# Prologue of a graph network kernel: relu rows of all blocks in one array, three buffers for the stored rows, another order of SyncE's transfers

### What is the reference?

```python
h = jnp.maximum(_layernorm(x, axis=-1), 0.0)        # x: 6250 nodes x 128, float32
# L0, over 206250 edges sorted by dst
theta = h[dst] - h[src]
w = jax.nn.sigmoid(jax.nn.relu(theta @ W1 + b1) @ W2 + b2)
agg = jax.ops.segment_sum(w * theta, dst, num_segments=n_nodes)
x = x + agg + indeg * (h @ W4 + b4)
h = jnp.maximum(_layernorm(x, axis=-1), 0.0)
# L1: two normalised graph convolutions (weights from edge_weight and degrees), layer norm after each
x = x + _L1_gnn_ref(h, edge_index, edge_weight, ...)
```

### What does the change do?

Relu rows go into H, which has a slice for each of the 13 blocks (block 0 takes the last slice, block 12 the first, where part of the edge list lies until it has been checked). `tst_a` and `pw3` get a third buffer each. SyncE loads the edge list after the stores of blocks 0 and 1 instead of before all of them, and stores h one block ahead instead of two; the stores of the bases and of the relative indices take other places. GpSimd makes the last block's second and third part, which VectorE made before. Loops of the prologue are written out. ScalarE waits for the edge check before block 8's rows. The diff, cut to its core:

```diff
-        stage_a = [stage, eqm[:, 0:TB, :]]
+        tst_a = [tst[0], tst[1], stage]
+        pw3 = [... for home in (oh[0], oh[1], rows[3])]
+        H_AT = [slice((NB - 1 - i) * TB, (NB - i) * TB) for i in range(NB)]
 # SyncE
             (loads of X in three parts)
-            sp.dma_start(dst_i, two(dst[0:EP])).then_inc(ld_edge, 16)
-            sp.dma_start(nxt_i, two(dst[1:EP + 1])).then_inc(ld_edge, 16)
-            (tail_i twice)
-            sp.dma_start(far_i, two(dst[FAR:FAR + FROWS * SP_E])).then_inc(ld_edge, 16)
             for b in range(2):
                 load_idx(b)
-            store_h(0, 0)
-            store_h(1, 1)
-            store_pair(0, first=True)   # h(i+2), window parts(i-1), p(i), for two blocks
-            store_pair(1)
-            store_pair(2)
-            (base_ready: base_d, fits_d; base_stored: base_all, slack)
-            store_pair(3)
-            (rel_made: relp_d, relr_d)
-            store_pair(4)
-            store_pair(NB // 2 - 1, ahead=1)
-            store_pair(NB // 2, blocks=1, ahead=0)
+            store_h(0)
+            for i in range(NB):
+                if i:
+                    store_window_parts(i - 1)
+                store_p(i)
+                if i + 1 < NB:
+                    store_h(i + 1)
+                if i == 1:
+                    load_ends()          # the five edge loads
+                if i == 5:
+                    (base_ready: base_d, fits_d)
+                if i == 7:
+                    (base_stored: base_all, slack)
+                if i == 9:
+                    (rel_made: relp_d, relr_d)
 # GpSimd
-                    wait_apart(pool, (s["pres_made"], i + 3), (win_stored[b], 16 * j + 16))
+                pool.wait_ge(s["pres_made"], i + 3)        # now for all 13 blocks
 # ahead of the first gather
+                pool.wait_ge(win_stored[2], 16 * ((NB - 2 + 2) // 3))
 # ScalarE
-                act.wait_ge(s["tr_done"], i + 1)
-                act.wait_ge(h_stored[b], 16 * j + 16)
-                    done = act.activation(stage_a[b][:, t, :], tile_of(X, i, t), ACT.Relu, ...)
+                    done = act.activation(H[:, H_AT[i], :][:, t, :], X[:, i * TB + t, :], ACT.Relu, ...)
+            act.wait_ge(base_ready, 1)       # ahead of pair 3
 # TensorE
-                    done = pe.transpose(psT_a[b][:, t, :], stage_a[b][:, t, :], ident[:, :])
+                    done = pe.transpose(psT_a[b][:, t, :], H[:, H_AT[i], :][:, t, :], ident[:, :])
 # VectorE, block i
-                    dve.wait_ge(p_stored[b], 16 * j + 16)
+                    if i > 2:
+                        dve.wait_ge(p_stored[i % 3], 16 * (i // 3))
-                    dve.wait_ge(win_stored[b], 16 * j + 16)
+                    if i > 2:
+                        dve.wait_ge(win_stored[i % 3], 16 * (i // 3))
-                    dve.wait_ge(s["pw_made"], i + 1)
+                    if i > 1:
+                        dve.wait_ge(s["pw_made"], i - 1)
 # VectorE, at the end
-            dve.tensor_copy(pw3[0][:, :, F:2 * F], pres[0][:, :, :]) ...
-            dve.tensor_tensor(pw3[0][:, :, 2 * F:3 * F], pres[0][:, :, :], pw3[0][:, :, F:2 * F], ALU.subtract) ...
```

More of the change, by code:

```diff
@@ L304, in build_program @@
         pres = [diff, gated]
-        pw3 = [oh[b][:, :, :].rearrange("p a b -> p (a b)").bitcast(BF16)[:, 0:TB * 3 * F]
-               .rearrange("p (t c) -> p t c", t=TB) for b in range(2)]
-        stage_a = [stage, eqm[:, 0:TB, :]]
+        tst_a = [tst[0], tst[1], stage]
+        pw3 = [home[:, :, :].rearrange("p a b -> p (a b)").bitcast(BF16)[:, 0:TB * 3 * F]
+               .rearrange("p (t c) -> p t c", t=TB) for home in (oh[0], oh[1], rows[3])]
+        H_AT = [slice((NB - 1 - i) * TB, (NB - i) * TB) for i in range(NB)]
         hT_a = [hT, eqm[:, TB:2 * TB, :]]
@@ L414, in build_program @@
         nodes = [
-            node_sems("a", "own stage_ready tr_done hT_ready p_mm q_mm pw1_made p_made pres_made q_out pool_own pw_made last_pw_made"),
+            node_sems("a", "own stage_ready tr_done hT_ready p_mm q_mm pw1_made p_made pres_made q_out pool_own pw_made"),
         ]
@@ L438, in build_program @@
         stat, sd, norm, rs = sem("stat"), sem("sd"), sem("norm"), sem("rs")
-        h_stored = [sem("h_stored0"), sem("h_stored1")]
-        p_stored = [sem("p_stored0"), sem("p_stored1")]
-        win_stored = [sem("win_stored0"), sem("win_stored1")]
+        h_stored = sem("h_stored")
+        p_stored = [sem(f"p_stored{b}") for b in range(3)]
+        win_stored = [sem(f"win_stored{b}") for b in range(3)]
         own_general = {1: [sel_made, sel_used, s_out, prep, *s_stored, *s_back, *res_stored[0:2]],
@@ L521, in _ @@
                 sp.dma_start(X[:, at, :], all_rows(x)[:, at, :]).then_inc(ld_x[part], 16)
-            sp.dma_start(dst_i, two(dst[0:EP])).then_inc(ld_edge, 16)
-            sp.dma_start(nxt_i, two(dst[1:EP + 1])).then_inc(ld_edge, 16)
-            sp.dma_start(tail_i[0:GROWS - 1, :], two(dst[0:EP])[1:GROWS, 0:P]).then_inc(ld_edge, 16)
-            sp.dma_start(tail_i[GROWS - 1:GROWS, :], dst[EP + 1 - P:EP + 1].rearrange("(a e) -> a e", a=1)).then_inc(ld_edge, 16)
-            sp.dma_start(far_i, two(dst[FAR:FAR + FROWS * SP_E])).then_inc(ld_edge, 16)
             for b in range(2):
@@ L533, in _ @@
             s = nodes[0]
[L535 to L551, removed]
@@ L553, in _ @@
-            store_h(0, 0)
-            store_h(1, 1)
-            store_pair(0, first=True)
-            store_pair(1)
-            store_pair(2)
[L559 to L563, removed]
@@ L564, in _ @@
-            sp.dma_start(slack[:, 0:GROWS], fits_d.rearrange("(a g) -> a g", a=1)).then_inc(base_back, 16)
-            store_pair(3)
-            sp.wait_ge(rel_made, 1)
-            sp.dma_start(two(relp_d), relp_all).then_inc(rel_stored, 16)
-            sp.dma_start(two(relr_d), relr_all).then_inc(rel_stored, 16)
-            store_pair(4)
-            store_pair(NB // 2 - 1, ahead=1)
-            store_pair(NB // 2, blocks=1, ahead=0)
-            for b in range(2):
-                sp.wait_ge(h_stored[b], 16 * ((NB + 1 - b) // 2 + 1))
-                sp.wait_ge(p_stored[b], 16 * ((NB + 1 - b) // 2 + 1))
+            uses_of = lambda b: (NB + 2 - b) // 3
@@ new lines, in load_ends @@
+            def load_ends():
+                sp.dma_start(dst_i, two(dst[0:EP])).then_inc(ld_edge, 16)
+                sp.dma_start(nxt_i, two(dst[1:EP + 1])).then_inc(ld_edge, 16)
+                sp.dma_start(tail_i[0:GROWS - 1, :], two(dst[0:EP])[1:GROWS, 0:P]).then_inc(ld_edge, 16)
+                sp.dma_start(tail_i[GROWS - 1:GROWS, :], dst[EP + 1 - P:EP + 1].rearrange("(a e) -> a e", a=1)).then_inc(ld_edge, 16)
+                sp.dma_start(far_i, two(dst[FAR:FAR + FROWS * SP_E])).then_inc(ld_edge, 16)
@@ new lines, in store_h, with store_p, store_window_parts @@
+            def store_h(i):
+                sp.wait_ge(s["stage_ready"], i + 1)
+                sp.dma_start(rows_of(table0, i)[:, :, F:2 * F], H[:, H_AT[i], :]).then_inc(h_stored, 16)
+            def store_p(i):
+                sp.wait_ge(s["p_made"], i + 1)
+                sp.dma_start(rows_of(table0, i)[:, :, 0:F], tst_a[i % 3][:, :, :]).then_inc(p_stored[i % 3], 16)
+            def store_window_parts(i):
+                sp.wait_ge(s["pw_made"], i + 1)
+                sp.dma_start(rows_of(pwin_d, i), pw3[i % 3]).then_inc(win_stored[i % 3], 16)
@@ new lines, in _ @@
+            store_h(0)
[8 more added lines that the diff above has]
+                if i == 5:
+                    sp.wait_ge(base_ready, 1)
+                    sp.dma_start(base_d.rearrange("(g e) -> g e", e=GPP), basef[:, :]).then_inc(base_stored, 16)
+                    sp.dma_start(fits_d.rearrange("(g e) -> g e", e=1), fits[:, :]).then_inc(base_stored, 16)
+                if i == 7:
+                    sp.wait_ge(base_stored, 32)
+                    sp.dma_start(base_all, base_d.partition_broadcast(P)).then_inc(base_back, 16)
+                    sp.dma_start(slack[:, 0:GROWS], fits_d.rearrange("(a g) -> a g", a=1)).then_inc(base_back, 16)
+                if i == 9:
+                    sp.wait_ge(rel_made, 1)
+                    sp.dma_start(two(relp_d), relp_all).then_inc(rel_stored, 16)
+                    sp.dma_start(two(relr_d), relr_all).then_inc(rel_stored, 16)
@@ L575, in _ @@
+            sp.wait_ge(h_stored, 16 * NB)
+            for b in range(3):
+                sp.wait_ge(p_stored[b], 16 * uses_of(b))
             sp.sem_inc(tables_ready[0], 1)
[L576 to L579, removed]
+            store_window_parts(NB - 1)
+            for b in range(3):
+                sp.wait_ge(win_stored[b], 16 * uses_of(b))
@@ L807, in _ @@
             s = nodes[0]
[L808 to L812, removed]
-                    wait_apart(pool, (s["pres_made"], i + 3), (win_stored[b], 16 * j + 16))
[L815 to L821, removed]
+            for i in range(NB):
+                pool.wait_ge(s["pres_made"], i + 3)
```

(37 more changed lines are left out.)

### Where does the old version spend its time?

The page is one execution under the profiler, slowest core; times in us unless marked ns, Lnnn a source line. Parts: engine busy times, 40 slices in busy tenths (PEclk is TensorE's granted clock), DMA queues, the critical chain, the costliest instruction groups (busy, mean ns, idle before and its releaser), DMA issues. The chain is left out here.

```text
span 3438.4 us, 79621 instructions
## 1 busy us (share of the span) xinstructions
PE 2899.5 (84%) x26341; PEld 2821.9 (82%) x26341; DVE 2558.9 (74%) x12749; ACT 1187.5 (35%) x3417; POOL 2371.0 (69%) x2461
## 2 busy tenths in 40 slices
PE   3476778888888888888888888789999999999999
PEld 3366668788888788887878788778999999999998
DVE  4444579999999999999999999889544443444443
ACT  3233445555555555555555555422100000000000
POOL 1477777777777777777777777536577773777774
PEclk7788899999999999999999999979999999999999
DMA  5566667777777777777777777633678777777776
GB/s 146 161 156 163 160 162 201 230 209 228 215 220 224 210 234 209 226 210 223 218 217 225 219 225 216 195 119 138 244 286 302 295 285 271 298 289 281 289 288 227
DMA packets 418836, 766.20 MB, mean 223 GB/s; under 512 B 158241, under 2 KB 296561, under 8 KB 408935
## 3 DMA queue, kind: packets, MB, share of 16 engines
q1 hardware_dynamic: 283052, 479.04, 40.6%
q0 software_dynamic: 104128, 267.61, 27.5%
q10 hardware_dynamic: 31248, 14.48, 1.6%
HBM read 602.46 MB, written 178.24 MB: 227 GB/s over the span
## 5 line engine op out<-in xcount | busy, mean ns | idle before, releaser
L851 POOL DMA_INDIRECT rows<-table,idx x1616 | 1559.2, 965 | 492.3 <-issue 472.8
L874 POOL DMA_INDIRECT V<-table,relr x792 | 768.5, 970 | 398.6 <-issue 226.0
L1234 PE MATMUL psA<-V,oh 128*128 128x131 f32 x3232 | 476.6, 292 | 208.0 <-ACT V L1010 206.3
L1234 PEld LDWEIGHTS psA<-V,oh 128*128 128x128 f32 x3232 | 418.5, 199 | 247.4 <-issue 148.6
L1221 PE MATMUL psE<-rows,neg 128*128 128x128 f32 x3232 | 469.0, 289 | 176.9 <-DMA rows<-table,idx 176.4
L1221 PEld LDWEIGHTS psE<-rows,neg 128*128 128x128 f32 x3232 | 405.5, 197 | 197.0 <-DMA rows<-table,idx 195.9
L1010 ACT ACTIVATE V<-rows,V 128x128 f32<-128x128 f32 x1616 | 516.8, 390 | 13.1
L1657 DVE SCALAR_TENSOR_TENSOR psE<-psE,v_w 128x128 f32<-128x128 f32 x1616 | 418.4, 317 | 65.3 <-PE psE L1221 64.2
L1005 ACT ACTIVATE V<-z,b2col 128x4 f32<-128x4 f32 x404 | 121.7, 301 | 917.5 <-DVE psE L1657 894.3
L1217 PE MATMUL psE<-pwin,ohT 128*128 128x128 bf16 x4848 | 348.4, 223 | 16.1 <-DMA pwin<-pwin_d 16.1
L1647 DVE TENSOR_SCALAR oh<-iota_row,relp 128x128 f32<-128x128 f32 x1616 | 346.2, 300 | 0.0
(11 more groups left out here) (203 smaller groups left out, 5108.3 us busy)
## 6 DMA issues: line engine op xcount, KB each, us to landing
A<-s_d SPq DMA_DIRECT2D x36, 3136.0 KB
H<-s_d SPq DMA_DIRECT2D x35, 3136.0 KB
relr<-relr_d SPq DMA_DIRECT2D x202, 256.0 KB
s_d<-A SPq DMA_DIRECT2D x57, 768.0 KB
s_d<-H SPq DMA_DIRECT2D x57, 768.0 KB
rows<-table,idx POOLq DMA_INDIRECT x1616
pwin<-pwin_d SPq DMA_DIRECT2D x202, 96.0 KB
s_d<-A SPq DMA_DIRECT2D x19, 832.0 KB
```

Source lines behind the costliest of these rows:

```text
L851: pool.indirect_dma_start(out=rows[u][:, j, :], out_offset=None, in_=tables[0], in_offset=bass.IndirectOffsetOnAxis(ap=idx[b][:, h * KU + ...
L874: pool.indirect_dma_start(out=g_slot[u][:, j, :], out_offset=None, in_=tables[n], in_offset=bass.IndirectOffsetOnAxis(ap=e_src[tile_no % 2 ...
L1234: pe.matmul(psA[b][:, 0:AW], oh[b][:, jj, :], V[b][:, jj, 0:AW], start=(jj == 0), stop=False)
```

### What were the times without the change?

| what | before |
|---|---|
| time, median of 3 runs (lowest to highest) | 3442.3 us (3441.94 to 3446.15) |
| the profiled execution's own time | 3440.38 us |
| its span in the profile | 3438.4 us |
| busy over the span: PE, DVE, ACT, GpSimd | 2899.5, 2558.9, 1187.5, 2371.0 us |
| VectorE busy in 0:20, 20:40, 40:60, 60:80, 80:100, 100:120, 120:140 us | 5.42, 1.98, 9.80, 17.05, 11.02, 5.55, 10.11 us |
| GB/s moved in the same stretches | 194, 169, 85, 178, 97, 148, 181 |
| busy share of the DMA engines in them | 0.89, 0.55, 0.29, 0.60, 0.34, 0.49, 0.61 |

### What did the forecast say?

It took a chain through the prologue's stores as the bound: 90 us of VectorE work, 8, 6 to 8 and 4 put the first gather at 107, 26 earlier; 3442.3 - 26 = 3416 us, 3403 to 3429 8 times in 10.

### Did it help?

Run time went down by 0.55%.

| | before | after |
|---|---|---|
| median (lowest to highest), 5 runs each on one chip | 3442.3 us (3437.34 to 3446.15) | 3423.6 us (3421.41 to 3426.17) |
| ratio, 95% interval | | 0.9945, 0.9931 to 0.9960 |
| the profiled execution's own time, its span | 3440.38, 3438.4 us | 3426.17, 3424.4 us |
| first relu row, first gather | 19.30, 133.14 us | 20.29, 110.77 us |
| last gather of the first pass starts | 2205.2 us | 2186.0 us |

The medians differ by 18.7 us. The profiled execution after the change is the slowest of its five and the one before lies 1.9 us under its median, so the two spans differ by less, 14.0 us.

A forecast was written before the change was run, and what follows sets the result against it.

The forecast's parts named there:

- ScalarE's stalls disappear: Prologue: ScalarE's three waits for stores of relu rows, 52.1 us, go; they overlap VectorE's 25.5 us for window parts.
- The edge loads' place: Prologue, SyncE's queue: edge loads moved behind the first stores hold up stores of blocks 1 and 2, costing VectorE 8 us.
- VectorE's own end: Prologue: without stalls VectorE's work, 20 us until the first rows and then about 70 us, would end near 90.
- The tail behind the indices: End of prologue: eight stores, about 2.6 MB, remain behind the relative indices' stores on SyncE's queue, costing 6 to 8 us more.
- the last landing: End of prologue: the last store lands some 4 us after VectorE's own work would end.
- The sum: Start of the first pass: the first gather comes at 107 instead of 133, 26 us earlier.
- Nothing later gives that back: After the first gather: the whole 26 us gain is kept to the kernel's end, giving 3416 us.
- the pass shifts with its first gather: Long first pass: with GpSimd's gathers 1559.2 us busy and 472.8 us of issue, it should shift rigidly with its start.
- The strongest way to the other side: Prologue's stores: the same megabytes in one row queue until the last land as late as before; 3444 us, no separate chance.
- The 2 us for straight-line code and GpSimd's last split: Prologue, in the case against a gain: straight-line code and the split that was once VectorE's add 2 us.

The follow-up runs named there:

- stored rows two deep: Changed kernel, but VectorE waits for the stores of block i - 2 of table rows and window parts; 3440.79 us, ratio 0.9980 to the kernel before.

### Why was the prediction nearly right, and which terms were mis-sized?

**Main cause.** The kernel went from 3442.3 to 3423.6 us because the deeper buffers let the prologue run on past stores that are held up in SyncE's queue. The first gather of the long first pass then starts at 110.77 instead of 133.14 us. With the buffers deep and the edge loads left ahead of the stores, where they had been, the kernel took 3421.73 us, 25.4 under the kernel before on its chip (its ratio's interval overlaps that of the full change): the loads' new place is not needed for any of it. With VectorE's table rows and window parts held to two blocks the kernel took 3440.79 us, only 6.3 us under the kernel before, and with the relu rows held to two blocks 3433.67, 13.5 under it. With both held to two blocks it took 3435.74 us, 7.8 under the kernel before on its chip. From the first relu row to the first gather the third buffers are worth 10.6 us and the relu array, with the order of its stores, 5.4 us, each taken out of the full change; with both held to two blocks that stretch is 13.8 us longer. The 10.6 and 13.8 us show in the medians too; the 5.4 us rest on one profile, since the interval of that kernel's ratio (0.9941 to 0.9974) overlaps that of the full change (0.9931 to 0.9960). The kernel before with only the edge loads moved took 3440.66 us, 2.9 under its own chip's 3443.53, and its stretch is 105.7 us, against 104.3 with both kinds of buffers held to two blocks. So the written-out loops, GpSimd's last split and SyncE's other order bring little as a sum, and none of them was run alone.

**ScalarE's stalls disappear: right, but their size misleads.** The prediction began with ScalarE's 52.1 us behind stores of relu rows, beside 25.5 us of VectorE's, and said that the two overlap. They do: the array that removed the 52.1 us is worth 5.4 us beside third buffers, while the buffers behind the 25.5 us are worth 10.6. The prediction named no price for ScalarE's new wait for the edge check; it lasted 18.10 us and cost VectorE 2.72.

**The edge loads' place: right that it moves a stall.** The prediction said that loads moved behind the first stores would hold up later ones, and put 8 us on it. It was 4.67 us at block 4 and 0.57 at block 5, 5.2 in all. Moved alone, in the kernel before, they turned a stall of 20.55 us into 1.60 at first and 11.42 later, with one of 13.26 for VectorE beside it, and brought 2.9 us of time.

**VectorE's own end: some 2 us too late.** It was put near 90 us without stalls. VectorE reached the last block at 91.40 us with 5.2 us of stalls behind it, and that block is 2.1 us of its work (three passes of 0.69 us), so without stalls it would have ended at about 88.3, an estimate.

**The tail behind the indices: mis-sized, and the largest miss.** The prediction put 6 to 8 us on the eight stores behind the relative indices (2432 KB by their sizes, where it said about 2.6 MB), and 4 us on the last landing. Behind the indices' stores one issue held SyncE for 7.53 us and the next ones for 0.92 to 2.31 us each. So the last table rows, written by 92.08, were issued at 105.99: 12.5 us after the 93.5 at which VectorE would have ended without a stall at the last block (91.40 and the 2.1 us). The landing and the start of the first gather took 4.8 us more. VectorE stood 12.18 us in the same stretch for a buffer of window parts, but GpSimd had split the parts made behind that stall by 107.58 us and then stood 2.66 us for the table rows: SyncE's issues were the path that ended last, though not by much.

**The sum.** The terms of the prediction, 90, 8, 6 to 8 and 4, add up to 108 to 110 us, while it wrote 107. The measured ones, 88.3, 5.2, 12.5 and 4.8, add up to the 110.77 us at which the first gather came, 22.4 us earlier than before instead of 26. So part of the closeness is luck: two terms were too large by 4.5 us together, the tail was too small by 4.5 to 6.5, and the written sum was 1 to 3 us under its own terms.

**"Nothing later gives that back": nearly true here, and not true in general.** The 22.4 us became 18.7 in the medians. In every kernel of the study the time fell by less than the first gather had moved, by 1.0 us (edge loads ahead) to 6.1 (stored rows two deep), leaving aside the one with the indices last. In the two profiles of before and after, the distance is 22.4 us at the first gather, 19.2 at the last gather of the first pass and 14.0 at the end, and the later one is the slowest of its five. What takes these few us wasn't found; single profiles differ by some 2 us already at the first relu row. The assumption that the pass shifts with its first gather broke where the indices were stored last: the gather came 34.3 us earlier than in the kernel before, and the time fell by 21.2. The pass needs the table, and also the indices and window parts, which SyncE loads only when all their stores have landed. In the changed kernel the first rows are used up at 125.3 us (ScalarE's scaling, 124.01 + 1.28), and the 17th gather needs their buffer at about 130.8 (110.77 + 16 x 1.25). So by an estimate from these two times only some 5.5 us of an earlier gather could be used before the other inputs set the pace.

**The strongest way to the other side** was that the same bytes in one row would land as late as before. They didn't: the queue had stood partly idle while engines waited, and from 40 to 60 us it now moved 243 GB/s instead of 85. The 2 us for straight-line code and GpSimd's last split were not measured by themselves.

### What carries over to other kernels?

When several engines wait for the same transfer queue, don't price a deeper buffer by the sum of its waits: 52.1 us of waits were worth 5.4 here, 25.5 us were worth 10.6. Follow the last input of the next stage back instead: in the changed kernel it had been written by 92.08 us and lay until 105.99 behind SyncE's other issues, while VectorE's wait of 12.18 us beside it ended early enough not to count. Here reordering the queue and deepening the buffers were substitutes: the edge loads moved alone brought 8.2 us of prologue, and nothing beside deep buffers. When the start of a stage is moved earlier, look for its second input: with the relative indices stored last, the first gather started 11.9 us earlier, and GpSimd then stood 11.57 us because the indices and window parts came back later.

### What did the runs show of the hardware?

The stores of the relative indices, 816 and 408 KB, and two edge loads of 816 KB are shaped as 102 rows, while the stores of a block have 128. While such a transfer is under way in the changed kernel the DMA engines are far from full although SyncE is held. Windows of the changed kernel: length, then PE, PEld, DVE, ACT and POOL busy, PE clock, DMA share, GB/s. The first lies in those two edge loads, the second in the stores of the indices with stores of blocks beside them, the third where only stores of blocks are left:

```profile
35.00:44.00 9.00, 5.36 (x29) 5.36 (x30) 5.91 (x27) 5.64 (x14) 2.19 (x3) 0.62 0.36 142
...
96.00:100.00 4.00, 0.00 (x0) 0.00 (x0) 0.00 (x0) 0.00 (x0) 0.00 (x0) 0.50 0.36 122
...
104.00:108.00 4.00, 0.00 (x0) 0.00 (x0) 1.55 (x3) 0.00 (x0) 1.76 (x2) 0.50 0.86 261
```

The trace also has each packet's start and length. From 35 to 44 us exactly six packets were in flight for 93% of the time, never fewer and at most eight.

The window parts issued at 88.75 us, right behind the index stores, freed VectorE's buffer only at 104.26: 15.5 us, where such a store of 384 KB took 3.1 us as a median of the prologue before. With the indices stored last, the window parts behind them took 19.6 us to land (transfers of 98 to 119 us: KB, median us to landing), but there 16 gathers were under way as well:

```profile
pwin_d<-oh SPq DMA_DIRECT2D x1, 384.0 KB, 19.6
```

So stores behind a transfer shaped as 102 rows landed late, while the engines together were busy for 0.36 of the time. No run changed the shape, so how much of the delay is due to it isn't shown.

The Trainium skill, on the page "DMA: Bandwidth & Descriptors" in the section "Why a DMA increments its semaphore by 16 and not by 1", says that a transfer issued from SyncE's queue is spread over the largest number of engines up to 16 that divides the slowest dimension on both sides. By that rule, 102 rows give 6 engines, an estimate of 6 / 16 = 0.375 of the engines; the trace's 0.36 in both windows and its six packets in flight agree.

A smaller point: the first relu row started anywhere from 17.86 to 20.29 us in the changed kernel and its variants, which have the same loads ahead of it, so a difference of 2 us at a single landmark of one profile isn't evidence.
